# A mixer's depthwise convolution as three shifted TensorE products instead of VectorE sums

### What is the reference?

```python
xz = jnp.einsum('btd,ed->bte', x, in_proj_w)          # x is layer-normalized
xs, z = jnp.split(xz, 2, axis=-1)
xc = jnp.transpose(xs, (0, 2, 1))
xc = jax.lax.conv_general_dilated(xc, conv_w, window_strides=(1,), padding=[(1, 1)],
         dimension_numbers=('NCH', 'OIH', 'NCH'), feature_group_count=d_inner)
xc = xc + conv_b[None, :, None]
xs = jnp.transpose(xc, (0, 2, 1))
x_dbl = jnp.einsum('btc,ec->bte', xs, x_proj_w)
dt = jnp.einsum('btr,cr->btc', x_dbl[..., :dt_rank], dt_proj_w) + dt_proj_b
gate = jax.nn.sigmoid(jnp.mean(dt, axis=-1))
# h = gate * h + (1 - gate) * xs along the sequence
y = y * jax.nn.silu(z) + D_param * xs
return jnp.einsum('btc,dc->btd', y, out_proj_w)
```

### What was edited?

The three taps are multiplied into the rows of the input projection's weight ahead of the transposes (`taps`, six ScalarE multiplications; one more bank of transposes and one more copy out, `sideT`). TensorE then makes each half and channel tile as three products into the same bank, the outer two on the input shifted by one position; ScalarE writes it out once, with the bias. The plain copy `xs` and VectorE's `conv` are gone. A projection now waits for both halves of the input, as each needs one position of the other. The memory of `xs`, which the ternary block used as `hg_half`, is now allotted under that name, and holds the scaled weights earlier. `ORDER` is another merge of the tracks, and `WARM` another set of counts (603 products of zeros in place of 801). The rest of `WARM`, and `ORDER`, are left out here.

```diff
...
 WARM = {
-    ("turn", "A", 0, 0): 87, ("logit", 0, 0): 29, ("turn", "A", 1, 0): 27, ("mix", 0, 0): 90, ("logit", 0, 1): 19,
-    ("mix", 0, 1): 120, ("turn", "B", 0, 0): 80, ("turn", "B", 0, 1): 46, ("fp4_turn", 1): 44, ("hq", 0, 0): 85,
-    ("hq", 0, 2): 21, ("turn", "C", 0, 0): 32, ("ckv", 0, 0): 12, ("hq", 0, 4): 58, ("max", 0, 0): 13,
-    ("max", 0, 5): 22, ("turn", "C", 0, 1): 16,
+    ("turn", "A", 0, 0): 82, ("mix", 0, 0): 106, ("mix", 0, 1): 116, ("turn", "B", 0, 0): 42, ("hq", 0, 0): 83,
+    ("hq", 0, 2): 25, ("turn", "C", 0, 0): 47, ("ckv", 0, 0): 11, ("max", 0, 0): 73, ("max_rows", 0): 18,
...
-        for ct in cts:
-            out += [("xs", b, ct, c) for c in C]
         for c in C:
-            out += [("conv", b, c, ct) for ct in cts]
+            out += [("xs", b, c, ct) for ct in cts]
+        for c in C:
             out += [("z", b, c, ct) for ct in cts]
             out += [("logit", b, c)]
...
-        xs = sb("xs", [P, CT, T + 2])
+        hg_half = sb("hg_half", [P, TH * F])[:]
...
-        hg_half = xs[:].rearrange("p n t -> p (n t)")[:, 0:TH * F]
+        tap_raw = hg_half[:, 0:3 * E].rearrange("p (k n d) -> p k n d", k=3, d=D)
+        sideT = hg_half[:, 3 * E:5 * E].rearrange("p (k e) -> p k e", k=2)
...
-            nc.gpsimd.memset(onesmat[:], 1.0)
-            nc.gpsimd.memset(xs[:, :, 0:1], 0.0)
-            link(nc.gpsimd.memset(xs[:, :, T + 1:T + 2], 0.0))
+            link(nc.gpsimd.memset(onesmat[:], 1.0))
...
+            def taps():
+
+
+                loaded(act, "conv")
+                for k in (1, 0, 2):
+                    for ct in range(CT):
+                        ins = nc.scalar.mul(tap_raw[:, k, ct, :], in_raw[:, ct, :], cw[:, ct, k:k + 1])
+                    ins.then_inc(s_taps, 1)
+
             def mixer_weights():
                 act.wait_ge(s_wprep, 1)
 
                 nc.scalar.copy(winT[:, 0:E], bank[BANKS["mixer_weights", 0]][:, 0:E])
                 nc.scalar.mul(winT[:, E:2 * E], bank[BANKS["mixer_weights", 0]][:, E:2 * E], 0.5).then_inc(s_wcopied, 1)
                 act.wait_ge(s_wprep, 2)
+                nc.scalar.copy(hg_half[:, 3 * E:5 * E], bank[BANKS["mixer_weights", 4]][:]).then_inc(s_wcopied, 1)
...
-            def xs_of(b, ct, c):
-                src = bank[BANKS["xs", b, ct, c]]
-                act.wait_ge(s_xs, 4 * b + 2 * ct + c + 1)
+            def xs_of(b, c, ct):
+                act.wait_ge(s_xs, part(b, c, ct))
                 if b:
-                    act.wait_ge(s_xc, 2 * CT * b)
-                    act.wait_ge(s_mix, 2 * b)
-
-                nc.scalar.activation(xc[:, ct, half(c)], src[:], ACT.Identity, bias=cb[:, ct:ct + 1], scale=cw[:, ct, 1:2])
-                nc.scalar.copy(xs[:, ct, 1 + c * BANK:1 + (c + 1) * BANK], src[:]).then_inc(s_raw, 1)
+                    act.wait_ge(s_mix, 2 * (b - 1) + c + 1)
+                nc.scalar.activation(xc[:, ct, half(c)], bank[BANKS["xs", b, c, ct]][:], ACT.Identity, bias=cb[:, ct:ct + 1]).then_inc(s_xc, 1)
...
-            def conv(b, c, ct):
-                h = slice(c * BANK, (c + 1) * BANK)
-                dve.wait_ge(s_raw, 4 * b + 2 * ct + 2)
-                link(nc.vector.scalar_tensor_tensor(out=xc[:, ct, h], in0=xs[:, ct, h], scalar=cw[:, ct, 0:1],
-                                                    in1=xc[:, ct, h], op0=ALU.mult, op1=ALU.add))
-                nc.vector.scalar_tensor_tensor(out=xc[:, ct, h], in0=xs[:, ct, c * BANK + 2:(c + 1) * BANK + 2], scalar=cw[:, ct, 2:3],
-                                               in1=xc[:, ct, h], op0=ALU.mult, op1=ALU.add).then_inc(s_xc, 1)
...
             def mixer_weights():
+                loaded(pe, "conv")
                 loaded(pe, "mixer")
+                pe.wait_ge(s_taps, 1)
                 dst = claim(BANKS["mixer_weights", 0], s_wcopied, 1)
-                turns(dst, [in_raw[:, n, :] for n in range(2 * CT)]).then_inc(s_wprep, 1)
-                dst = claim(BANKS["mixer_weights", 1], s_wcopied, 2)
+                turns(dst, [tap_raw[:, 1, ct, :] for ct in range(CT)] + [in_raw[:, CT + ct, :] for ct in range(CT)]).then_inc(s_wprep, 1)
+                pe.wait_ge(s_taps, 3)
+                dst = claim(BANKS["mixer_weights", 4], s_wcopied, 2)
...
-            def xs_of(b, ct, c):
-                pe.wait_ge(s_xT[b][c], seq("A") + 1)
-                pe.wait_ge(s_wcopied, 1)
-                dst = claim(BANKS["xs", b, ct, c], s_raw, 4 * b + 2 * ct + c + 1)
-                mm(dst[:], winT[:, ct * P:(ct + 1) * P], xT[b][:, half(c)]).then_inc(s_xs, 1)
+            def xs_of(b, c, ct):
+
+
+                for n in C:
+                    pe.wait_ge(s_xT[b][n], seq("A") + 1)
+                pe.wait_ge(s_wcopied, 2)
+                dst = claim(BANKS["xs", b, c, ct], s_xc, part(b, c, ct))
+                q0, q1 = c * BANK, (c + 1) * BANK
+                first, last = max(q0 - 1, 0), min(q1 + 1, T)
+                e = slice(ct * P, (ct + 1) * P)
+                mm(dst[:], winT[:, e], xT[b][:, q0:q1], True, False)
+                mm(dst[:, first + 1 - q0:BANK], sideT[:, 0, e], xT[b][:, first:q1 - 1], False, False)
+                mm(dst[:, 0:last - 1 - q0], sideT[:, 1, e], xT[b][:, q0 + 1:last], False, True).then_inc(s_xs, 1)
...
```

More of the change, by code:

```diff
@@ L73 @@
 ORDER = (
[L74 to L81, removed]
+    "mmmmmmmmwmmmnmmnnnnmmmmmmwmnmmmaammmmmmmmmmmaambaanabbbabbnnnbbwwwnaaaawwaaaaaaaaaaaaaabbabaaaabbbbabbbnaaaaaaanbnnnbnbb"
@@ new lines @@
+    "nbbbbxxxxnnnbbbbxbxnxbxxbxxxxcbbbbxbsxsssssvscnnxsnnnnnvssvsbssnnxxxvvvcssssxvossxvsvvnoxxxxssssssnxxvsscccvxsnsvvvcssds"
+    "osxxxxvsxxxsvsxxxxsvssxvxvoxxxxxosxssxsvssdvssexvssscevssseeddxdvssvcssoxvvvoxxxxxxcxxxxxssssvssvssddcccccccccvsssvssccs"
+    "xvssvsscxccccvvvoxxxxxxxxcdcccxcxxddcsssxscxxxcxcccvsxccsvsxxsxvxsxssxvsssvssxeexxvxssxxvsevssxvvssosdvdssvssxsvddxxssvs"
+    "sxxvxsssvxssddxxdddddvssssvvssxvdddedsovsssdxxxovddvsxsvsssxddsvssvdooxvvsdssoxdxxdxxddddsvxsdsssffvsvsssesvssvvoxxxsfsx"
@@ L82 @@
+    "xxevssxsxxxxxxexvvvexoxxxssxssxxvssvssoxvxsssvsxxssvsxvxsssxxvvvooexfxexfsxssxsxxxvsxvsgxssxxvxssgsxvgxssvxxssxvsssxvsxs"
+    "vssxvvssxvsxsvssxsvsxssxxvxesxxxvsvsggsssovvssvssovssvsssevfsssvseesvssfevvvefoefoeeeohfffgghhffgffggfhfhgghfghgggghhggh"
+    "hhhhhhhh"
 )
 WARM = {
-    ("turn", "A", 0, 0): 87, ("logit", 0, 0): 29, ("turn", "A", 1, 0): 27, ("mix", 0, 0): 90, ("logit", 0, 1): 19,
-    ("mix", 0, 1): 120, ("turn", "B", 0, 0): 80, ("turn", "B", 0, 1): 46, ("fp4_turn", 1): 44, ("hq", 0, 0): 85,
@@ L187, in banks @@
         if name == "mixer_weights":
-            return [s + (n,) for n in range(4)], s
+            return [s + (n,) for n in range(5)], s
         if name in ("max", "score"):
@@ L409, in two_layer_program @@
         out_dram = out.rearrange("b (n p) d -> p (b n) d", p=P)
-        n_load = {"x0": 1, "x1": 1, "x2": 1, "mixer": 8, "fp4": 5, "att": 8, "tern": 2}
+        n_load = {"x0": 1, "x1": 1, "x2": 1, "conv": 2, "mixer": 6, "fp4": 5, "att": 8, "tern": 2}
         s_load = {n: sem("load_" + n) for n in n_load}
@@ L417, in two_layer_program @@
             [[sem(f"{name}{b}_{c}") for c in C] for b in range(B)] for name in ("stats", "rstd", "norm", "xn", "xnT", "xT"))
-        (s_wprep, s_wcopied, s_vrep, s_xs, s_raw, s_xc, s_z, s_tz, s_sz, s_logit, s_tgate, s_gates, s_drive, s_scan, s_glu, s_y, s_mix,
-         s_x1) = map(sem, ("wprep", "wcopied", "vrep", "xs", "raw", "xc", "z", "tz", "sz", "logit", "tgate", "gates", "drive", "scan",
+        (s_taps, s_wprep, s_wcopied, s_vrep, s_xs, s_xc, s_z, s_tz, s_sz, s_logit, s_tgate, s_gates, s_drive, s_scan, s_glu, s_y, s_mix,
+         s_x1) = map(sem, ("taps", "wprep", "wcopied", "vrep", "xs", "xc", "z", "tz", "sz", "logit", "tgate", "gates", "drive", "scan",
                            "glu", "y", "mix", "x1"))
@@ L484, in _ @@
             by_tile = lambda v: v.rearrange("(n p) -> p n", p=P)
-            for dst, src in ((in_raw, in_proj_w.rearrange("(n p) d -> p n d", p=P)), (cw[:], conv_w.rearrange("(n p) a k -> p n (a k)", p=P)),
-                             (cb[:], by_tile(conv_b)), (dpar[:], by_tile(D_param)), (dtb[:], by_tile(dt_proj_b)),
+            for dst, src in ((in_raw, in_proj_w.rearrange("(n p) d -> p n d", p=P)), (cw[:], conv_w.rearrange("(n p) a k -> p n (a k)", p=P))):
+                sp.dma_start(dst, src, allow_slow_non_contiguous=True).then_inc(s_load["conv"], 16)
+            for dst, src in ((cb[:], by_tile(conv_b)), (dpar[:], by_tile(D_param)), (dtb[:], by_tile(dt_proj_b)),
                              (dtw[:], dt_proj_w.rearrange("(n p) r -> p n r", p=P)), (xpw[:], x_proj_w[0:R, :]), (out_raw, out_proj_w)):
@@ L658, in mixer_weights @@
                 act.wait_ge(s_wprep, 2)
+                nc.scalar.copy(hg_half[:, 3 * E:5 * E], bank[BANKS["mixer_weights", 4]][:]).then_inc(s_wcopied, 1)
+                act.wait_ge(s_wprep, 3)
```

(22 more changed lines are left out.)

### What does the profiler show before the change?

One profiled execution on the slowest core, in us unless ns is written; L12 is line 12 of the kernel. 1 busy time (PEld: TensorE's weight loads), 2 busy tenths in 40 slices (PEclk: granted clock), 3 DMA queues, 4 the chain that ended last, 5 costly groups with the idle time before them and its releaser, 6 DMA issues.

```text
span 489.9 us, 9126 instructions
## 1 busy us (share of the span) xinstructions
PE 436.6 (89%) x3454; PEld 244.7 (50%) x3454; DVE 390.0 (80%) x714; ACT 247.0 (50%) x406; POOL 100.8 (21%) x154
## 2 busy tenths in 40 slices
PE   8988888988899787968979999998669899999996
PEld 7577767575444342432543544563233433324775
DVE  4898989999688999999898888878697777903554
ACT  2610223311655435617536465775337366789883
POOL 4201212111322230400410102442210102212221
PEclk9899999999899999989999999999999999999999
DMA  5300000177038510000002730304830000000001
GB/s 152 98 2 3 1 0 2 36 170 184 1 91 182 118 44 0 2 2 0 2 0 59 168 81 2 82 2 113 191 84 1 2 0 2 1 1 1 23 21 45
DMA packets 30474, 24.14 MB, mean 49 GB/s; under 512 B 4896, under 2 KB 30176, under 8 KB 30432
## 3 DMA queue, kind: packets, MB, share of 16 engines
q1 hardware_dynamic: 29920, 23.50, 19.9%
q10 hardware_dynamic: 512, 0.07, 0.1%
HBM read 6.67 MB, written 4.19 MB: 22 GB/s over the span
## 4 chain that ended last, share of the span: by engine, by line
PE 52%; DVE 30%; ACT 7%; issue 5%; POOL 3%; DMA 1%; ACTq 0%; DVEq 0%; POOLq 0%
PE banks L1114 48%; DVE mx L1032 9%; DVE my L1032 4%; PE banks L1130 3%; ACT probs L766 3%; DVE xn L859 2%; DVE bst L850 2%; POOL rstd L582 2%; POOL probs L638 1%; DVE qr L942 1%; DVE xc L875 1%; DVE qa L936 1%; ACT xs L822 1%; DVE bmax L932 1%; DVE qr L944 1%
## 5 line engine op out<-in xcount | busy, mean ns | idle before, releaser
L766 ACT ACTIVATE probs<-banks 128x1024 f32<-128x1024 f32 (+2 forms) x160 | 143.2, 941 | 72.2 <-PE banks L1114 70.5
L1032 DVE TENSOR_REDUCE mx<-banks 128x2 f32<-128x1024 f32 (+2 forms) x112 | 122.9, 1142 | 21.4 <-PE banks L1114 20.8
L1114 PE MATMUL banks<-Ks,Qs 120*128 120x512 f16 (+3 forms) x384 | 92.8, 332 | 10.1 <-DVE mx L1032 6.6
L1114 PE MATMUL banks<-Qs,Ks 121*128 121x512 f16 (+3 forms) x384 | 82.0, 330 | 5.5 <-DMA Qs<-negm 2.5
L1114 PE MATMUL banks<-probs,vaug 128*32 128x512 f32 (+3 forms) x768 | 80.6, 497 | 6.0 <-POOL probs L638 5.5
L638 POOL TENSOR_SCALAR_AFFINE_SELECT probs<-probs 128x512 f32<-128x512 f32 x64 | 43.5, 683 | 188.8 <-ACT probs L766 188.6
L1114 PEld LDWEIGHTS banks<-Qs,Ks 121*128 121x128 f16 x384 | 29.4, 98 | 72.1 <-issue 20.5
L1114 PEld LDWEIGHTS banks<-Ks,Qs 120*128 120x128 f16 x384 | 36.2, 99 | 48.6 <-DVE mx L1032 15.3
L1032 DVE TENSOR_REDUCE my<-banks 128x2 f32<-128x768 f32 (+3 forms) x48 | 48.0, 1041 | 6.2 <-PE banks L1114 5.9
L1114 PE MATMUL banks<-zerob 128*128 128x128 bf16 x801 | 49.4, 223 | 2.8 <-POOL ident L549 1.8
L1114 PEld LDWEIGHTS banks<-zerob 128*128 128x128 bf16 x801 | 47.9, 100 | 7.5 <-issue 3.8
(11 more groups left out here) (163 smaller groups left out, 598.0 us busy)
## 6 DMA issues: line engine op xcount, KB each, us to landing
Qs<-rsplit SPq DMA_DIRECT2D x48, 128.0 KB
Ks<-rsplit SPq DMA_DIRECT2D x48, 128.0 KB
split_scratch<-split SPq DMA_DIRECT2D x24, 128.0 KB, 2.4
Qs<-split_scratch SPq DMA_DIRECT2D x16, 96.0 KB
Ks<-split_scratch SPq DMA_DIRECT2D x16, 96.0 KB
out_dram<-x SPq DMA_DIRECT2D x4, 256.0 KB, 2.3
x<-L_attn_x_dram SPq DMA_DIRECT2D x2, 256.0 KB, 2.9
cossin<-rotary_dram SPq DMA_DIRECT2D x1, 512.0 KB, 3.2
```

The lines of the kernel that those rows point to most:

```text
L766: nc.scalar.activation(probs[k % 2][:, h0:h0 + nh, 0:w], src, ACT.Exp, scale=SCALE).then_inc(s_exp, 1)
L1032: nc.vector.tensor_reduce(dst, src, AX, ALU.max).then_inc(s_mx, 1)
L1114: return nc.tensor.matmul(o, l, r, start=start, stop=stop)
```

### How long did it take before?

| what | value |
|---|---|
| median of 3 runs | 491.07 us (489.16 to 491.71) |
| the profiled execution's own time | 491.67 us |
| its span in the profile | 489.9 us |
| TensorE matmuls, busy | 436.6 us (89%), 3454 instructions |
| TensorE weight loads, busy | 244.7 us (50%) |
| VectorE, busy | 390.0 us (80%), 714 instructions |
| ScalarE, busy | 247.0 us (50%) |
| GpSimd, busy | 100.8 us (21%) |
| chain of work that ended last | TensorE 52%, VectorE 30%, ScalarE 7%, issue 5%, GpSimd 3%, DMA 1% |

### Faster or slower?

New time over old: 0.9924, so faster.

The kernel after the change takes 487.42 us (median of 19 runs, 485.1 to 490.43); the kernel before takes 491.12 us (19 runs, 488.99 to 494.04). The ratio is 0.9924 with a 95% interval of 0.9903 to 0.9945: 3.7 us faster. The profiled execution of after took 490.43 us, 3.0 us above its median, that of before 491.67 us, 0.6 us above. So the two traces are only 1.2 us apart (spans 488.7 and 489.9 us), and the size of the gain is read from the medians.

The account below looks back on a forecast made before the run. VectorE was taken as the limit over mostly the first 125 us, TensorE only from 12 to 25 us. Saving 9 us and adding 2.5 us gave -6.5 us: 484.5 us, range 477.5 to 491 us, 8 times in 10.

Parts of the forecast that it names:

- Nine microseconds of VectorE's sums lie on the path: Mostly the first 125 us: six of the eight pairs of removed VectorE sums count, saving 9 us; the rest count nothing.
- A product costs 0.54 us: Each of 16 added TensorE products priced like the input projection, 15.2/28 = 0.54 us, together 8.7 us.
- forecast sum of -9 + 2.5 us: Whole kernel: 9 us saved on VectorE less 2.5 us of added products at the start, giving -6.5 us.
- The products cost 2.5 us, at the start: First sequence, where TensorE is full: eight products add 4.3 us, about 1.8 us replaces zero products, 2.5 us stay.
- the scaled weights hide behind the first normalization: At the start: scaling the weights and their extra transposes should cost no time, hidden behind the first normalization.
- The zeros were fill, so little is credited for 198 fewer: TensorE loses 198 products of zeros, 12.2 us, but they only filled waits, so little gain is credited.
- The new merge can move either way by some microseconds: The new order of steps: some microseconds either way, the main uncertainty, not entered in the sum.
- the other side: Slower case: TensorE paces the front too, VectorE's freed time becomes waiting, about 496 us; chance of slower 0.11.

### Why was the prediction right in direction and range, and too large in size?

**The main cause.** The kernel became 3.7 us faster (491.12 to 487.42 us, ratio 0.9924) because two things came together: VectorE, which paces much of the first 125 us, lost 12 us of sums, and order and counts of zeros were cut anew so that TensorE's added products went into its gaps. Neither gains alone: the new convolution with the old order and counts took 495.7 us, the new order and counts with the old convolution 498.4 us. That VectorE's freed time is needed was seen by putting the sums back as bare load into the new kernel, with TensorE's work and the order untouched: 7.5 us slower (ratio to the kernel before 1.0076). About 1.5 us of that is TensorE's clock, which fell where TensorE then waited longer, which leaves an estimated 6 us for VectorE's own time. That run has VectorE's old load and TensorE's new one, and is 3.7 us slower than the kernel before; but it has another order and other counts too, so the 3.7 us are not the price of the products.

**"Nine microseconds of VectorE's sums lie on the path": right in kind, too large.** It was argued from VectorE being busy 10.8 to 11.6 of 12 us where the sums stood. Putting the sums' load back cost 7.5 us with the clock's share, an estimated 6 us without it. What was missed: the sums of the first half of the first sequence were worth 0.4 us, because in the new order VectorE waits 5.70 us there for the first gate. And the worth depends on the order: under the old one, leaving the sums out saved 2.7 us.

**"A product costs 0.54 us": wrong by more than a third.** This is the term that was mis-sized. The busy time of a group was divided by the trace's count of instructions, but a float32 product of 512 columns is two instructions. It takes 0.86 us, measured from start to start over three products, so the change adds 13.7 us to TensorE, not 8.7 us, and the forecast sum of -9 + 2.5 us would have been -9 + 5.1 = -3.9 us. That this meets the measured -3.7 us is luck: the sum holds nothing for the new order and counts, which are worth more than that (below). The Trainium skill, in "FP8 and Floating Point Precision" under "TensorE Precision Notes", gives a true float32 product four passes through the array; the trace agrees, as four passes of 512 columns at 2.4 GHz are an estimated 0.85 us.

**"The products cost 2.5 us, at the start": too low.** At the start the first half of the mixer ended 3.6 us later (residual sum at 36.88 instead of 33.27 us), the second half 0.8 us later, with four pairs of sums already gone. So the first sequence gained nothing where a gain of 3.5 us was reckoned (6 us of sums less 2.5 us). The price over the whole kernel was not measured. That the scaled weights hide behind the first normalization held up to 0.75 us: the first projection starts at 12.99 instead of 12.24 us.

**"The zeros were fill, so little is credited for 198 fewer": wrong as soon as the products are there.** Whether it was true of the kernel before was not tested. With the new convolution, 198 fewer zeros cost 4.0 us in the old order (495.7 to 499.7 us) and gained 10.3 us in the new one (497.7 to 487.4 us). In the new order with the old 801 zeros, zeros of 2.73 and 2.62 us ran between real work and held it up. In the old order with the new 603 zeros TensorE waited, the granted clock fell to 0.72 in a stretch of 12 us, and eight matmul instructions took 4.98 us that take 2.53 us at full clock.

**"The new merge can move either way by some microseconds": far too weak.** The convolution moved to TensorE, with the old order and counts, took 495.7 us, 4.6 us more than before; this is the case that the prediction named as the other side, TensorE pacing the front for about 496 us, and TensorE's share of the chain from 50 to 104 us rose from 11.5% to 62.3%. The new order and counts with the old convolution took 498.4 us. Only all three together give 487.4 us. So the merge was worth 8.3 us, more than the whole gain, but only with this convolution. The forecast put it at nothing; without it the kernel would have been slower, so that the direction came out right is owed to a term that the sum left out.

**What stays open.** How much of the 8.3 us is order and how much counts can't be told, since each alone loses. Nor is the price of the 16 products under the new order measured by itself: with them left out the kernel took 488.8 us, but TensorE's clock fell to 0.84 and 0.89 between 12 and 37 us and to 0.72 between 61 and 73 us, so two effects are mixed. Nor is it shown where along the kernel the 3.7 us are gained: the two profiled executions lie 1.2 us apart, and there the new kernel is level at the attention's fifth unit (208.93 and 208.99 us) and 1.2 us ahead at the last residual sum (484.84 and 486.05 us).

### What carries over to other kernels?

Count what one product is in the trace (start to start of a known sequence) before multiplying a group's mean by the number of new ones. When work moves from one engine to another in a statically ordered kernel, price the order and any filler with it: here the same exchange was 4.6 us slower with the old ones and 3.7 us faster with ones cut to fit. A run that leaves work out, or puts it back as bare load that nobody reads, also moves TensorE's waits and with them its clock (0.72 in one stretch of the first, 0.86 in one of the second): look at the granted clock by stretch before reading its time as a price.

### What did the runs show of the hardware that was not expected?

Taking 13.7 us of products off TensorE bought nothing (488.8 us without them, 487.4 us with them). Where it then waited, the granted clock fell, and four matmul instructions that took 1.88 us took 3.62 us, the lower of the two levels, 1.2 instead of 2.4 GHz. "The default state is throttled, and activity releases the throttle", says the Trainium skill in "TensorE: Matmul & The Clock Gate" under "What's actually happening"; the trace agrees, with 0.84, 0.89 and 0.72 in stretches where the kernel with the products has 1.00.
